# Audio tower on one core: issue orders as one list per pair, setup and border reordered, bias in fp32r

## The chip, the cores and the metric

The kernel runs on 1 core of one Trainium2 chip. The metric is the device time in microseconds of one execution. The engines are TensorE (PE; its weight loads are PEld), VectorE (DVE), ScalarE (ACT), GpSimd (POOL) and SyncE (SP, which here only issues DMAs).

## The reference

32 spectrograms of 80 x 750 are cut in 186 patches each (5952 tokens), embedded, and sent through attention and a mixture of experts. All is fp32.

```python
x = jnp.einsum('bnp,pd->bnd', patches, W) + b          # 640 -> 256, then layer norm with gamma, beta
...
scores = jnp.einsum('bhqd,bhkd->bhqk', q, k) * hs ** (-0.5)      # 16 heads of 16
p = jax.nn.softplus(scores)
p = p * p * causal
attn = p / (jnp.sum(p, axis=-1, keepdims=True) + 1e-09)
out = jnp.einsum('bhqk,bhkd->bhqd', attn, v)
h = h + (out @ w_proj.T + b_proj)                       # of layernorm(h)
...
# experts, on layernorm(h): softmax over 8, top 2, capacity 930 tokens for each expert
hmid = relu(einsum('ceh,ehi->cei', inputs_tokens, experts_inter))    # 256 -> 1024
out = einsum('cei,eih->ceh', hmid, experts_out) * inputs_weights     # 1024 -> 256, added to h
```

## The kernel before

The program has two blocks. The first works on 16 pairs of spectrograms (372 tokens a pair), the second on the 8 experts, and the block border is a barrier of all engines.

Most fp32 operands are split in two fp32r parts (high and rest), so that a product is two or three single-pass products. The ACT copies give the high parts (`x_hi`, `xt_hi`, `q_hi`, `k_hi`), the DVE subtractions the rest (`x_lo`, `xt_lo`, `q_lo`, `k_lo`). The two read the same PSUM bank one after the other. The transposes, the output projection (`p_w`, `p_bias` with `one_rows`) and the router (`wr`) are plain fp32.

A pair goes through these steps. Tokens: `x_hi`, `x_lo`, two DMAs that stack 40 more rows (`stack`), three `tok_tile` on PE (L968 is the line of `products`, which all of PE's grouped products go through), `take_tok` on ACT, and the two layer norms `front_a` to `front_d` on DVE with `guess` on ACT in between. Attention: `turn_x` (transposes, L994), `qk` four times, `values` four times, and eight units w = 0 to 7 of four heads each: `scores` on PE (L1091, L1096), `expo` on ACT (L569), `clamp` on DVE (L801), `loga` on ACT (L574), `soft` on DVE (L808), `square` on ACT (L578), `weigh` on PE (L1112). Then `take_u`, a DMA that gathers the denominators (`move_den`, L593), `divide` (L816 to L819), a DMA back (`move_rden`), `spread_rden` (L1017), `scale_heads` (L824), `project`, `residual` (L831, L834), `guess2`, `norm2`, `turn_x2` (L994), `x2t_copy`, `logits`, `top_two`, `top_exps`, `weights`, `ranks`, `read_ranks`, `places` and `lists`, the last being six indirect DMAs of POOL (L476) that write each token into its experts' lists.

PSUM: four banks hold two score units, two hold `heads_out`, and two are `work[0]` and `work[1]`. All else that PE computes goes through these two. `open_bank` (in the PE block) lets each filling of a work bank wait for the reader of the filling before it in the same bank.

Every engine issues in program order. What sets the order before is a clock of slots: a pair is 8 units, a step has a slot in quarters of a unit relative to its pair, `walk` goes over the pairs with `body`, and `do` issues the steps whose slot it is. The units themselves are written into each `body` with fixed lags (`behind`): clamp and expo at lag 0, `loga` and `soft` at 1, `square` at 2, `weigh` at 3, `scores` one ahead. The PE list is that of the diff. `turn_x2` is one step that fills `work[0]` and then `work[1]`; the fillings of these banks before it are `qk(n, 1, 0)` and `qk(n, 1, 1)` of a later pair.

The setup: SP loads the token weights into `stage` (which lies in `probs_all`), DVE splits them, SP moves parts of them to other partitions (`mel_moved`). PE and ACT begin only after all 24 steps of POOL (`pool_setup`), which make constants and clear `v`. The weights of q and k, and then those of v, are loaded into `stage` one after the other and split by DVE in `split_rest`.

The border: SP loads the weights of expert 0 once the last `weigh` is done. ACT makes `w1h0` and `w2h0` and DVE `w1l0` inside the walk, at pair index 17. In the second block POOL makes another identity (`ident2`, L1230, L1232), clears the two `got` buffers (L1235) and starts to gather (L1244).

Of the kernel before, what the change touches and what calls it, by code (L numbers as in the profile page):

```python
# [18 lines left out]
ALU = mybir.AluOpType  # L19
# [26 lines left out]
def audio_tower(nc, x, tok_w, tok_b, gamma, beta, wqk_t, wv_t, wp_t, b_proj, wr_t, b_router, w_in, w_out,  # L46
# [44 lines left out]
    with ExitStack() as ctx:  # L91
# [18 lines left out]
        assert CT * INNER == ITILES * D and CT * INNER <= RING * 4 * N  # L110
        w_here = sem("w_here")
# [4 lines left out]
        with ExitStack() as mem:  # L116
# [12 lines left out]
            ident = sb("ident", [P, P])  # L129
# [18 lines left out]
            p_bias = sb("p_bias", [P, D])  # L148
            one_rows = sb("one_rows", [P, T])
# [33 lines left out]
            u = [sb(f"u{i}", [P, 4, NP]) for i in range(2)]  # L183
            DEN_CUT = 6
# [41 lines left out]
            w_stage_free = sem("w_stage_free")  # L226
# [69 lines left out]
            def behind(i, w, lag):  # L296

                return (i, w - lag) if w >= lag else (i - 1, w - lag + UNITS)

            def do(steps, i, w, part):  # L300


                for slot, step in steps:
                    if int(4 * slot) % (4 * UNITS) == 4 * w + part:
                        behind_by = int(4 * slot) // (4 * UNITS)
                        if here(i - behind_by):
                            step(i - behind_by)

            def walk(eng, body):


                for i in range(-2, PAIRS + 3):
                    body(i)

            def keys(b, kt):

                return b * N + kt * K0
# [24 lines left out]
            def _(sp):  # L342
# [12 lines left out]
                sp.wait_ge(dve_setup, 3)  # L355
# [5 lines left out]
                def later_setup():  # L361

                    sp.dma_start(p_bias[0:1, :], b_proj).then_inc(setup_moved, 16)
                    sp.dma_start(one_rows[0:1, :], words(one_line[:, 0:T])).then_inc(setup_moved, 16)
                    sp.dma_start(p_w[:], wp_t.rearrange("(c p) n -> p c n", p=P)).then_inc(setup_moved, 16)
                    sp.wait_ge(w_stage_free, 1)
                    sp.dma_start(stage[:, 0:CT * D].rearrange("p (c n) -> p c n", c=CT),
                                 wv_t.rearrange("(c p) n -> p c n", p=P)).then_inc(w_loaded, 16)
# [11 lines left out]
                def load_x(n2, parts):  # L380

                    sp.wait_ge(xl_made, n2)
                    for cols, src in parts:
                        sp.dma_start(cols, src).then_inc(x_loaded, 16)

                def move_rden(n):

                    need(sp, inv_made, n + 1)
                    need(sp, spread_done, 4 * n)
                    for part in range(2):  # L390
                        sp.dma_start(words(rden[HEADS * part:HEADS * part + HEADS, :]),
                                     words(den_hl[:, part, :])).then_inc(rden_moved, 16)

# [10 lines left out]
                def body(i):  # L404
                    if here(i - 2):
                        store_h1(i - 2, out_pairs[i - 2])
                    if here(i - 2):
                        store_tokens(i - 2, tokens_pairs[i - 2])
                    if here(i - 1):
                        move_rden(i - 1)  # L410
                    if here(i + 2):
                        stack(2 * (i + 2) + 2)
                    if i == -2:
                        sp.dma_start(stage[:, 0:CT * 2 * D].rearrange("p (c n) -> p c n", c=CT),
                                     wqk_t.rearrange("(c p) n -> p c n", p=P)).then_inc(w_loaded, 16)
                    if here(i + 3):
# [1047 lines left out]
```

## Time and profile before

| what | value |
|---|---|
| three runs | 1276.68, 1279.45, 1285.1 us; median 1279.45 |
| the profiled execution | 1274.57 us, its span 1272.8 us |
| mean granted clock of PE | 0.868 |
| busy | PE 1105.5 us (87%), PEld 982.0 (77%), DVE 773.6 (61%), ACT 594.7 (47%), POOL 339.7 (27%) |
| pair pipeline | about 31 to 871 us of the span |
| experts | about 906 to 1272.8 us |

All times in the views are microseconds from the start of the span. An engine's idle time counts only where that engine is on the path that sets the end. The granted clock is given as a share of PE's full speed: 1.00 is the upper of its two levels (2.4 GHz), 0.50 the lower (1.2 GHz), and what lies between is a stretch with both.

### The profile page before, as it was taken

The page shows a single profiled execution, that of the slowest core. Times are in us where ns is not written, and L with a number is a line of the kernel's source. Part 1 is how long each engine was busy: PE and PEld are TensorE (multiplying, and loading weights), DVE is VectorE, ACT ScalarE, POOL GpSimd, SP SyncE. Part 2 cuts the span into 40 slices and gives each one's busy share as a digit, 9 for nine tenths or more (in the row PEclk, how much of TensorE's full clock was granted, in tenths as well). Part 3 has the DMA queues.
Part 4 walks back from the last instruction along what each step waited for, and adds up shares of the span by engine and source line. Part 5 has one row for each costly group of instructions (what it writes and reads, how often), then busy time and mean ns, then how long its engine had stood idle before and what let it go on. Part 6 is the DMA issues. An engine that isn't in the chain of part 4 may idle for free. (4 is left out here: it accounts for less than half of the span.)

```text
span 1272.8 us, 26146 instructions
## 1 busy us (share of the span) xinstructions
PE 1105.5 (87%) x10672; PEld 982.0 (77%) x10672; DVE 773.6 (61%) x2154; ACT 594.7 (47%) x1058; POOL 339.7 (27%) x256
## 2 busy tenths in 40 slices
PE   0588999999999999999999999741699999999997
PEld 0576877878878878878878777631599999999997
DVE  4467578678688688687686776542345445444541
ACT  1266656655566565565565566410224223422420
POOL 5000002202102112012021122125545545465523
PEclk9778978968888878779779889765799999999999
DMA  5311113112222221121221111031214333442422
GB/s 115 80 41 43 27 44 64 31 44 41 48 50 43 46 49 39 44 55 28 51 59 26 27 25 27 19 91 25 80 16 104 100 45 92 109 108 37 112 23 31
DMA packets 78152, 68.04 MB, mean 53 GB/s; under 512 B 34609, under 2 KB 72920, under 8 KB 77872
## 3 DMA queue, kind: packets, MB, share of 16 engines
q1 hardware_dynamic: 59024, 53.13, 15.6%
q0 software_dynamic: 17408, 12.85, 8.2%
q8 instruction: 84, 1.38, 0.5%
q10 hardware_dynamic: 1600, 0.38, 0.1%
q14 instruction: 36, 0.29, 0.1%
HBM read 36.93 MB, written 20.01 MB: 45 GB/s over the span
## 5 line engine op out<-in xcount | busy, mean ns | idle before, releaser
L476 POOL DMA_INDIRECT table<-entry,place_i x96 | 130.5, 1359 | 731.9 <-DVE place_i L915 479.0
L1091 PE MATMUL score<-qm,kh 32*128 32x116 f32 (+2 forms) x1536 | 157.9, 312 | 11.3 <-DVE probs_all L808 11.2
L1254 POOL DMA_INDIRECT out<-y,lists x64 | 115.7, 1808 | 143.8 <-DVE y L1336 133.2
L1293 ACT ACTIVATE hh<-inner 128x468 fp32r<-128x468 f32 x128 | 71.9, 561 | 171.6 <-PE inner L1382 171.6
L1091 PEld LDWEIGHTS score<-qm,kh 32*128 32x128 f32 (+1 forms) x1536 | 122.5, 203 | 32.9 <-issue 12.9
L1396 PE MATMUL rows<-w2l,hh 128*117 128x256 f32 x512 | 143.7, 281 | 0.0
L1327 DVE SCALAR_TENSOR_TENSOR hl<-inner,hh 128x468 fp32r<-128x468 f32 x128 | 82.6, 646 | 86.9 <-ACT hh L1293 86.9
L808 DVE SCALAR_TENSOR_TENSOR probs_all<-score,probs_all 128x744 f32<-128x744 f32 x128 | 118.6, 926 | 26.7 <-ACT probs_all L574 26.7
L569 ACT ACTIVATE probs_all<-score 128x744 f32<-128x744 f32 x128 | 100.6, 786 | 65.0 <-PE score L1096 65.0
L968 PE MATMUL work<-mel_wa,xa 120*124 120x256 f32 (+1 forms) x384 | 98.5, 294 | 31.4 <-DMA xb<-xa 31.4
L574 ACT ACTIVATE probs_all<-probs_all 128x744 f32<-128x744 f32 x128 | 105.0, 820 | 30.7 <-DVE probs_all L801 30.3
L1091 PE MATMUL score<-qm,kl 32*128 32x116 f32 (+2 forms) x768 | 110.3, 292 | 0.0
L578 ACT ACTIVATE probs_all<-probs_all 128x744 f32<-128x744 f32 x128 | 104.8, 819 | 1.8 <-DVE probs_all L808 1.4
L801 DVE TENSOR_SCALAR probs_all<-probs_all 128x744 f32<-128x744 f32 x128 | 73.4, 573 | 48.6 <-ACT probs_all L569 46.2
L1112 PE MATMUL heads_out<-probs_all,v 128*32 128x122 f32 (+2 forms) x3072 | 99.1, 274 | 3.9 <-ACT probs_all L578 3.9
L1112 PEld LDWEIGHTS heads_out<-probs_all,v 128*32 128x32 f32 x3072 | 74.3, 129 | 31.6 <-issue 25.4
L968 PEld LDWEIGHTS work<-mel_wa,xa 120*124 120x124 f32 (+1 forms) x384 | 72.0, 187 | 33.0 <-issue 31.3
L968 PE MATMUL work<-mel_wb,xb 120*124 120x256 f32 (+1 forms) x384 | 94.4, 283 | 0.0
L1336 DVE TENSOR_SCALAR y<-rows,lists 117x256 f32<-117x256 f32 x64 | 30.9, 483 | 101.7 <-PE rows L1396 101.7
L968 PE MATMUL work<-p_w,u 128*124 128x256 f32 x384 | 92.0, 383 | 0.0
L1396 PEld LDWEIGHTS rows<-w2l,hh 128*117 128x117 f32 x512 | 91.5, 179 | 0.0
L994 PE MATMUL work<-ident,xn 124*128 124x124 f32 x192 | 39.8, 349 | 57.4 <-DVE kl L795 27.9
(176 smaller groups left out, 2746.5 us busy)
## 6 DMA issues: line engine op xcount, KB each, us to landing
probs_all<-in_w_in SPq DMA_DIRECT2D x8, 1024.0 KB, 5.3
xraw<-in_w_out SPq DMA_DIRECT2D x8, 1024.0 KB, 7.7
out<-h SPq DMA_DIRECT2D x16, 372.0 KB
tokens<-xn SPq DMA_DIRECT2D x16, 372.0 KB
xa<-xa SPq DMA_DIRECT2D x16, 310.6 KB
xb<-xa SPq DMA_DIRECT2D x16, 310.6 KB
xraw<-in_x SPq DMA_DIRECT2D x16, 233.8 KB, 4.6
xraw<-in_x SPq DMA_DIRECT2D x16, 232.5 KB, 4.8
```

The costliest lines, as they stand in the source:

```text
L476: pool.indirect_dma_start(out=table_dram[:, :], out_offset=bass.IndirectOffsetOnAxis(ap=place_i[:T, c, k:k + 1], axis=0), in_=entry[:T, c, ...
L569: act.activation(probs[w % RING].rearrange("p (a q) -> p a q", a=2), score[:, s:s + 2, 0:2 * N], ACT.Exp, scale=SCALE).then_inc(exp_done, 1)
L574: act.activation(probs[w % RING], probs[w % RING], ACT.Ln, bias=1.0).then_inc(ln_done, 1)
L578: act.activation(probs[w % RING], probs[w % RING], ACT.Square).then_inc(square_done, 1)
L801: dve.tensor_scalar(probs[w % RING], probs[w % RING], LN_MAX, None, ALU.min).then_inc(clamp_done, 1)
L808: dve.scalar_tensor_tensor(out=a, in0=x_, scalar=SCALE, in1=a, op0=ALU.mult, op1=ALU.max).then_inc(max_done, 1)
L968: last = pe.matmul(o, lhs, rhs, start=(t == 0), stop=(t == len(terms) - 1))
L1091: last = pe.matmul(o[:, :, col:col + q1 - q0], kk[r:r + 32, ct, at + key:at + key + m], qm[r:r + 32, part, :, ct, at + q0:at + q1], start= ...
L1112: last = pe.matmul(heads_out[half][32 * j:32 * j + 32, b * N + first:b * N + last_], values_at[:, b, kt, HT * ct + 4 * half + j, :], buf[: ...
L1254: pool.indirect_dma_start(out=out[:, :], out_offset=bass.IndirectOffsetOnAxis(ap=lists_sb[b][:S, s, 0:1].bitcast(U32), axis=0), in_=y[:S, ...
L1327: dve.scalar_tensor_tensor(out=hl[a][:, t, :], in0=inner[t % 4][:, 0:HALF], scalar=0.0, in1=words(hh[a][:, t, :]), op0=ALU.max, op1=ALU.su ...
L1396: last = pe.matmul(rows[s % 2][:S, 0:D], h_[:, t, at:at + S], w_[b][:, t, :], start=(k == 0), stop=(k == 3 * ITILES - 1))
```

## The change

All five engines get one list of steps per pair, `(late, step)`: in round i the step is issued for pair i - late. Units are steps like all others, and slots, `do`, `behind` and the `body` functions are gone. `turn_x`, `turn_x2`, `xt_hi`, `xt_lo` and `x2t_copy` are cut in two steps, one for each bank. In the setup ACT makes the high parts of all weights, `qk_raw` and `v_raw` have their own place (in `u`) and are loaded at once, POOL's constants are waited for only where they are used, and DVE's constants come behind the split of the weights. Behind the walk ACT and DVE convert the first expert's weights; `ident` lives through both blocks, and DVE clears `got`. The bias of the projection is split in two fp32r rows, multiplied with two rows of ones.

```diff
+            def walk(steps):
+                first, last = min(late for late, _ in steps), max(late for late, _ in steps)
+                for i in range(first, PAIRS + last):
+                    for late, step in steps:
+                        if here(i - late):
+                            step(i - late)
...
-            p_bias = sb("p_bias", [P, D])
-            one_rows = sb("one_rows", [P, T])
+            p_bias = sb("p_bias", [P, D], F32R)
+            one_rows = sb("one_rows", [P, T], F32R)
...
+                sp.dma_start(qk_raw, wqk_t.rearrange("(c p) n -> p c n", p=P)).then_inc(qk_w_loaded, 16)
+                sp.dma_start(v_raw, wv_t.rearrange("(c p) n -> p c n", p=P)).then_inc(v_w_loaded, 16)
                 sp.wait_ge(own, 3)
...
+                    (16, lambda n: move_rden(n)),
+                    (13, lambda n: stack(2 * n + 2)),
+                    (12, lambda n: load_x(n)),
+                    (16, lambda n: store_h1(n, out_pairs[n])),
+                    (16, lambda n: store_tokens(n, tokens_pairs[n])),
...
-                act.wait_ge(pool_setup, 24)
+                act.wait_ge(patch_w_loaded, 16 * 2)
+                act.activation(mel_wa[:MELS], stage[:MELS, :].rearrange("p (f d) -> p f d", f=TAPS),
+                               ACT.Copy).then_inc(mel_hi_made, 1)
+                act.activation(mel_wb[:MELS], stage[:MELS, :].rearrange("p (f d) -> p f d", f=TAPS),
+                               ACT.Copy).then_inc(mel_hi_made, 1)
```

ACT's new list, in short (late in brackets): expo 5 (3), q_hi 0 (2), loga 5 (3), expo 6 (3), k_hi 0 (2), take_u 0 (3), loga 6, square 4, expo 7, square 5, loga 7, square 6 (3), expo 0 (2), guess2 (4), loga 0 (2), square 7 (3), top_exps (5), take_tok 0, 1 (1), square 0 (2), take_u 1, move_den (3), guess 0 (1), take_v 0, expo 1, take_v 1, q_hi 1, k_hi 1, loga 1, expo 2 (2), x_hi 0 (0), x2t_copy 0 (4), loga 2, expo 3 (2), x_hi 1 (0), x2t_copy 1 (4), guess 1 (1), square 1, 2, loga 3, expo 4 (2), xt_hi 0, 1 (1), loga 4, square 3 (2).

DVE's new list: xt_lo 1 (1), soft 4 (2), x_lo 0 (0), clamp 5 (2), scale_heads 3 (3), q_lo 0 (1), soft 5, clamp 6 (2), k_lo 0 (1), x_lo 1 (0), soft 6 (2), places (5), clamp 7 (2), residual (3), soft 7 (2), clamp 0 (1), top_two (4), soft 0 (1), weights (4), norm2 (3), front_a, front_b (0), clamp 1 (1), divide (2), q_lo 1, k_lo 1, soft 1, clamp 2 (1), front_c (0), read_ranks (4), soft 2 (1), scale_heads 0 (2), clamp 3 (1), front_d (0), scale_heads 1, 2 (2), soft 3, clamp 4 (1), xt_lo 0 (0).

PE's, before and after:

```diff
                 steps = [
-                    (-8.25, lambda n: tok_tile(n, 0)),
-                    (-7.5, lambda n: tok_tile(n, 1)),
-                    (-7.0, lambda n: tok_tile(n, 2)),
-                    (-3.0, lambda n: turn_x(n)),
-                    (-2.25, lambda n: qk(n, 0, 0)),
-                    (-2.25, lambda n: qk(n, 0, 1)),
-                    (-1.0, lambda n: values(n, 0, 0)),
-                    (-1.0, lambda n: values(n, 0, 1)),
-                    (-0.5, lambda n: values(n, 1, 0)),
-                    (-0.5, lambda n: values(n, 1, 1)),
-                    (1.0, lambda n: qk(n, 1, 0)),
-                    (1.75, lambda n: qk(n, 1, 1)),
-                    (12.0, lambda n: spread_rden(n, (0,))),
-                    (12.0, lambda n: spread_rden(n, (1,))),
-                    (12.5, lambda n: spread_rden(n, (2,))),
-                    (12.5, lambda n: spread_rden(n, (3,))),
-                    (14.75, lambda n: project(n, 0)),
-                    (14.75, lambda n: project(n, 1)),
-                    (14.75, lambda n: project(n, 2)),
-                    (18.25, lambda n: turn_x2(n)),
-                    (18.75, lambda n: logits(n)),
-                    (23.0, lambda n: ranks(n)),
+                    (1, lambda n: tok_tile(n, 2)),
+                    (3, lambda n: weigh(n, 5, v[n % 2])),
+                    (3, lambda n: weigh(n, 6, v[n % 2])),
+                    (3, lambda n: weigh(n, 7, v[n % 2])),
+                    (2, lambda n: values(n, 0, 0)),
+                    (2, lambda n: values(n, 0, 1)),
+                    (2, lambda n: scores(n, 1)),
+                    (2, lambda n: values(n, 1, 0)),
+                    (2, lambda n: values(n, 1, 1)),
+                    (2, lambda n: qk(n, 1, 0)),
+                    (2, lambda n: qk(n, 1, 1)),
+                    (2, lambda n: scores(n, 2)),
+                    (5, lambda n: ranks(n)),
+                    (4, lambda n: turn_x2(n, 0)),
+                    (2, lambda n: scores(n, 3)),
+                    (4, lambda n: turn_x2(n, 1)),
+                    (3, lambda n: spread_rden(n, (0,))),
+                    (2, lambda n: weigh(n, 0, v[n % 2])),
+                    (3, lambda n: spread_rden(n, (1,))),
+                    (3, lambda n: spread_rden(n, (2,))),
+                    (2, lambda n: scores(n, 4)),
+                    (2, lambda n: weigh(n, 1, v[n % 2])),
+                    (2, lambda n: weigh(n, 2, v[n % 2])),
+                    (1, lambda n: turn_x(n, 0)),
+                    (1, lambda n: turn_x(n, 1)),
+                    (2, lambda n: scores(n, 5)),
+                    (1, lambda n: qk(n, 0, 0)),
+                    (3, lambda n: spread_rden(n, (3,))),
+                    (2, lambda n: weigh(n, 3, v[n % 2])),
+                    (2, lambda n: scores(n, 6)),
+                    (1, lambda n: qk(n, 0, 1)),
+                    (3, lambda n: project(n, 0)),
+                    (2, lambda n: scores(n, 7)),
+                    (3, lambda n: project(n, 1)),
+                    (3, lambda n: project(n, 2)),
+                    (2, lambda n: weigh(n, 4, v[n % 2])),
+                    (1, lambda n: scores(n, 0)),
+                    (4, lambda n: logits(n)),
+                    (0, lambda n: tok_tile(n, 0)),
+                    (0, lambda n: tok_tile(n, 1)),
                 ]
```

The border:

```diff
+                walk(steps)
+                act.wait_ge(w_here, 32)
+                act.wait_ge(scores_done, UNITS * PAIRS)
+                act.activation(w1h0, w1, ACT.Copy).then_inc(w_hi, 1)
+                act.activation(w2h0, w2, ACT.Copy).then_inc(w_hi, 1)
...
-                pool.memset(ident2[:], 0.0).then_inc(id_made, 1)
-                pool.affine_select(out=ident2[:], in_=ident2[:], compare_op=ALU.not_equal, fill=1.0, base=0,
-                                   pattern=[[-1, P]], channel_multiplier=1).then_inc(id_made, 1)
-                for b in range(2):
-                    pool.memset(got[b][:], 0.0).then_inc(got_clear, 1)
...
+                for b in range(2):
+                    dve.memset(got[b][:], 0.0).then_inc(got_clear, 1)
```

## Rows read from the trace of the kernel before

**Rows 1.** Stages: PE, PEld, DVE, ACT, POOL busy, PE clock, DMA share, GB/s.

```profile
127.40:762.20 634.80, 597.45 (x6687) 516.49 (x6687) 474.94 (x1504) 383.76 (x713) 97.24 (x72) 0.84 0.20 42
762.20:871.50 109.30, 74.56 (x780) 61.84 (x778) 59.77 (x243) 42.76 (x74) 25.39 (x18) 0.75 0.19 43
...
906.04:1272.80 366.76, 357.60 (x2418) 337.78 (x2416) 161.13 (x236) 111.15 (x172) 174.05 (x119) 0.99 0.32 68
```

**Rows 2.** The same columns, for stretches of one pair.

```profile
401.80:405.10 3.30, 0.54 (x4) 0.34 (x4) 3.20 (x11) 1.70 (x4) 0.00 (x0) 1.00 0.04 7
...
406.20:420.20 14.00, 14.00 (x150) 11.57 (x146) 12.55 (x39) 8.98 (x16) 0.00 (x0) 0.52 0.40 97
...
401.80:449.80 48.00, 45.24 (x515) 39.26 (x515) 36.43 (x119) 29.72 (x55) 7.73 (x6) 0.86 0.20 46
```

**Rows 3.** Waits, 127.4 to 762.2: waiter, awaited, us in total, times, longest.

```profile
DVE h L831 <- PE work L968: 42.1, 13, 4.7
...
DVE probs_all L801 <- ACT probs_all L569: 34.2, 17, 2.5
...
PE work L994 <- DVE kl L795: 27.4, 13, 2.4
...
DVE h L834 <- PE work L968: 17.9, 13, 1.5
...
PE work L994 <- DVE qm L789: 9.5, 13, 0.7
```

**Rows 4.** PE's timeline: start, duration, instruction, [idle before <-releaser].

```profile
56.68 0.39 PE L968 MATMUL work<-v_wh,xth 128*128 128x256 f32 x1 [0.88 <-DVE qm L789]
...
410.29 0.68 PE L1091 MATMUL score<-qm,kh 32*128 32x116 f32 x4
...
412.44 0.97 PE L1017 MATMUL work<-rden,pick 128*128 128x372 f32 x2
...
424.11 0.43 PE L1091 MATMUL score<-qm,kh 32*128 32x116 f32 x4
...
425.39 0.59 PE L968 MATMUL work<-p_bias,one_rows 128*124 128x256 f32 x2
425.83 1.89 PE L968 MATMUL work<-p_w,u 128*124 128x256 f32 x8
...
434.75 0.28 PE L968 MATMUL work<-v_wl,xth 128*128 128x256 f32 x1
434.87 0.28 PE L968 MATMUL work<-v_wh,xth 128*128 128x256 f32 x1
```

**Rows 5.** Timeline of ACT, DVE and ACT's DMA queue in one pair.

```profile
446.36 1.03 ACT L548 ACTIVATE qm<-work,even_odd 128x372 fp32r<-128x372 f32 x2
...
449.32 1.11 DVE L789 SCALAR_TENSOR_TENSOR qm<-work,even_odd,qm 128x372 fp32r<-128x372 f32 x2
...
450.79 0.56 ACTq L593 DMA_DIRECT2D den<-u  x1
...
454.57 0.19 DVE L816 TENSOR_SCALAR den_eps<-den 96x62 f32<-96x62 f32 x1
```

**Rows 6.** Timeline of the setup.

```profile
21.26 1.95 ACT L511 ACTIVATE xa<-xraw 80x994 fp32r<-80x994 f32 x2 [19.17 <-POOL token_id L469]
...
24.05 0.74 SPq L378 DMA_DIRECT2D xb<-xa  x1
...
31.35 0.55 PE L968 MATMUL work<-mel_wa,xa 121*124 121x256 f32 x1 [31.35 <-DMA xb<-xa]
```

**Rows 7.** Timeline of the last pair's drain and of the border.

```profile
824.90 0.53 ACTq L593 DMA_DIRECT2D den<-u  x1
...
832.51 0.19 DVE L816 TENSOR_SCALAR den_eps<-den 96x62 f32<-96x62 f32 x1 [8.73 <-DMA den<-u]
...
888.14 3.55 POOL L1235 MEMSET got<- 128x2048 f32 x2
892.58 1.12 POOL L1244 DMA_INDIRECT got<-tokens,lists  x1 [0.90 <-POOL got L1235]
```

More of the change, by code:

```diff
@@ L918, in _ @@
                 steps = [
-                    (-12.75, lambda n: n and x_lo(n, 0)),
-                    (-12.0, lambda n: n and x_lo(n, 1)),
-                    (-6.0, lambda n: front_a(n)),
-                    (-5.5, lambda n: front_b(n)),
-                    (-5.0, lambda n: front_c(n)),
-                    (-3.25, lambda n: front_d(n)),
-                    (-2.75, lambda n: xt_lo(n)),
-                    (-1.25, lambda n: q_lo(n, 0)),
-                    (-1.0, lambda n: k_lo(n, 0)),
@@ new lines, in _ @@
+                    (2, lambda n: soft(n, 4)),
+                    (0, lambda n: n and x_lo(n, 0)),
+                    (2, lambda n: clamp(n, 5)),
+                    (3, lambda n: scale_heads(n, (3,))),
+                    (1, lambda n: q_lo(n, 0)),
+                    (2, lambda n: soft(n, 5)),
+                    (2, lambda n: clamp(n, 6)),
+                    (1, lambda n: k_lo(n, 0)),
+                    (0, lambda n: n and x_lo(n, 1)),
+                    (2, lambda n: soft(n, 6)),
@@ new lines, in _ @@
+                    (5, lambda n: places(n)),
+                    (2, lambda n: clamp(n, 7)),
+                    (3, lambda n: residual(n)),
+                    (2, lambda n: soft(n, 7)),
+                    (1, lambda n: clamp(n, 0)),
+                    (4, lambda n: top_two(n)),
+                    (1, lambda n: soft(n, 0)),
+                    (4, lambda n: weights(n)),
+                    (3, lambda n: norm2(n)),
+                    (0, lambda n: front_a(n)),
+                    (0, lambda n: front_b(n)),
@@ new lines, in _ @@
+                    (1, lambda n: clamp(n, 1)),
+                    (2, lambda n: divide(n)),
+                    (1, lambda n: q_lo(n, 1)),
+                    (1, lambda n: k_lo(n, 1)),
+                    (1, lambda n: soft(n, 1)),
+                    (1, lambda n: clamp(n, 2)),
+                    (0, lambda n: front_c(n)),
+                    (4, lambda n: read_ranks(n)),
+                    (1, lambda n: soft(n, 2)),
+                    (2, lambda n: scale_heads(n, (0,))),
+                    (1, lambda n: clamp(n, 3)),
@@ L961, in _ @@
                 split_rest()
-                walk(dve, body)
+                constants()
+                dve.wait_ge(w_loaded, 16 * 4)
+                walk(steps)
+                dve.wait_ge(w_hi, 1)
+                dve.tensor_tensor(w1l0, w1, words(w1h0), ALU.subtract).then_inc(w_lo, 1)
             @block.tensor
```

361 lines of the change are left out of this document (157 added, 204 removed).

## Prediction

> **What bounds the kernel now.** I read the stretches by stage first. Most of the time is in the pair pipeline: 634.8 us from 127.4 to 762.2, which is 13 pairs, so 48.83 us a pair. TensorE (PE) is busy 94% of it, but at a mean granted clock of 0.84 [rows 1]. The experts behind it run 357.6 of 366.8 us busy at 0.99; the diff leaves their loops alone, so I move nothing there. Between the two lie 109.3 us in which the last pair drains, and the border from 871.5 to 906.0 [rows 1].
>
> Then one pair in close stretches [rows 2]. From 401.8 to 405.1 PE is busy only 0.54 us. In the 14.0 us from 406.2 its granted clock is 0.52, that is, nearly all at the lower of the two levels, though PE is busy without a break. The pair as a whole has 45.24 us of PE work in 48.0 and 36.43 of VectorE (DVE).
>
> Then the waits over the 13 pairs [rows 3]. PE waits in one place: `turn_x2`, whose second half fills the work bank that `qk(n,1,1)` filled just before it, so that it has to wait until DVE has done `k_lo` (27.4 us, 13 times), and whose first half waits likewise for `q_lo` (9.5 us, 13 times). That is 2.84 us a pair, and behind it comes the half clock. DVE has slack: its three largest waits sum to 42.1 + 34.2 + 17.9 = 94.2 us, 7.2 a pair. So its own work with the gaps inside its chains is 48.83 - 7.2 = 41.6 us a pair at most. Its busy time, 36.4, is the lower bound. Between them I take 38.7: the smaller waits of the same view that are left out above are some 3 us a pair.
>
> **What a pair costs when nothing waits.** First the price of the half clock. One `scores` step took 2.15 us at the lower level (410.29 to 412.44) and 1.28 at the upper (424.11 to 425.39) [rows 4], a factor of 0.6. The 14 us of rows 2 would then be 8.4: the half clock costs 5.6 us a pair (bounds 0 and 7). The bias products: each is two fp32 passes, 0.44 us (425.39 to 425.83). In fp32r one pass of 256 columns follows the next after 0.12 us (434.75 to 434.87) [rows 4]. Three a pair save 3 x 0.32 = 0.96 us (bounds 0 and 1.3). PE's floor is thus 45.24 - 5.6 - 0.96 = 38.7 us. DVE's is 38.7 too. The two become equal, and neither can go lower.
>
> **The new lists.** PE's list alternates the banks: `values` 0, `values` 1, `qk` 0, `qk` 1, `ranks` 1, `turn_x2` 0, `turn_x2` 1, `spread` 0, 1, 0, `turn_x` 0, 1 and so on, with a `scores` or `weigh` between most of them. I followed one round, step after step with the durations of the timeline. The old stop is gone, but three short ones come in its place.
> - `ranks` fills bank 1, with only one `scores` step between it and `qk(n,1,1)`. From the end of `qk(n,1,0)` the readers need 1.03 (two copies on ScalarE, ACT), 1.1 (`q_lo`) [rows 5] and some 0.5 (`k_lo`), 2.6 in all. PE has 1.1 + 1.28 = 2.4 to fill. Wait about 0.3.
> - The second `turn_x2` needs `read_ranks`, which DVE issues only behind `k_lo`, `soft`, `clamp` and `front_c` (0.5 + 0.85 + 0.5 + 1.5). Wait about 0.6.
> - `spread` 1 needs `x2t_copy(n,1)`, which ACT issues behind an `x_hi` of 1.0. Wait about 0.5.
>
> `q_lo`, `k_lo`, `scale_heads` and `proj_taken` arrive before their next bank filling, by 0.2 to 1.5 us. On DVE, `front_a` waits 0.6 for the last token tile and `front_b` 0.4 for ACT's guess. With hand-overs of 0.1 us my walk closes after 40.5 us. The sum of the waits is bounded by 0 (P = 38.7) and by the 2.84 of before put on top of the floor (P = 41.5).
>
> **Does the clock stay up?** The stop of 2.1 us (27.4 / 13), with one of 0.7 (9.5 / 13) close before it [rows 3], was followed by the half clock in every pair. A single gap of 0.88 us before 56.68 was not [rows 4]. The new waits of 0.6 and 0.5 us lie within 2.5 us of each other, among narrow products. That is between the two. Where it falls, 14 us at the half level hold other work than before (`scores`, `qk`, projection) but at the same factor, so they cost 5.6 us: P = 46. I take it that it falls in one pair of four: 40.5 + 0.25 x 5.6 = 41.9 us.
>
> The Trainium skill has a rule that speaks against this change: "TensorE: Matmul & The Clock Gate", section "A second HAM failure mode: psum-queue depth-cycling", says that PE going idle briefly and often while it cycles through PSUM banks makes the clock swing between the two levels. The trace agrees in kind, since a stop of some 2.8 us at two bank openings brings 14 us of half clock [rows 2, 3]; whether shorter stops do, no row shows. By that rule the fall would come in every pair, the second rival below.
>
> **Setup.** PE starts at 31.35, when the stacked `xb` of pair 0 has landed; its issue was at 24.05 [rows 6]. What held that issue was ACT, which waited for all 24 steps of GpSimd (POOL) until 21.26 before it did `x_hi(0)` [rows 6]. Now ACT starts with the two copies of the token weights when these land at about 6.0 (2 x 1.9, like its weight copies of this size), then `x_hi(0)` (1.95), end at 11.8. DVE's `mel_wl` ends at 10.3; SP issues the four weight moves (4.2 us) and then the stack, at 14.5 to 16.1. With the same 7.3 us to landing PE starts at 22.5, about 9 us earlier. The extra loads of 768 KB ahead in SP's queue are in that. The norm chain of pair 0 is 1.6 us shorter, as `x_lo(1)` goes behind it. Together 10.6 us (bounds 4 and 12). The rest of the setup (constants, splits, memsets) lies on DVE between 13 and 23 us, while PE is doing the first tiles until about 29.7. It costs nothing; without that cover it would be up to 8 us.
>
> **Filling.** The first two pair intervals take 77.9 us before (49.5 to 127.4). They fill with the same steps and stop at the same openings. I take 5 us a round off, less than the 6.9 of a full round since less of each list is there: 10 us (bounds 0 and 15).
>
> **Draining and border.** From the last `turn_x` to the end of the last `weigh` it is 61 us before. New: 17 for the rest of that round, 31 for the next (no tiles, no front), 2 for three `weigh` steps, so 50 (-10.6; bounds -15 and 0). Behind it the chain is as before, through the copy of the denominators, which took 7.6 us there [rows 7]. `norm2` of the last pair now stands behind `top_two` and `weights` of the one before, but loses the 2.3 us `w1l0` ahead of it: zero. The places of the last pair but one come some 6 us later, their six indirect DMAs end later, and `weights` of the last pair waits for them: +4.5 us (bounds 0 and 6). At the border POOL made an identity and cleared `got` (3.55 us) before the first gather at 892.58, from 885.7 on [rows 7]. Now DVE clears the first half of it in 1.8 us, beside the list load that lands at 888.3: -4.3 us. The copies of the first experts' weights move behind the walk, under the 12 us of the last list DMAs: nothing.
>
> **The sum.** 1274.6 (the profiled execution; span 1272.8) - 10.6 - 10 - 10.6 + 4.5 - 4.3 = 1243.6, less 13 x (48.83 - P). With P = 41.9 that is 90.1, so 1153.5. The median of the runs shown, 1279.45, lies 4.9 above the profiled one: 1158.4, say 1158.
>
> **Rivals.** All with the 4.9 added.
> - The clock never falls. For it: no single new wait is over 0.6 us. Against: hand-overs that I have left out, and three waits close together. P = 40.5, time 1140. Chance 0.25.
> - The clock falls in every pair, as by the skill's rule above. For it: it did so each time before. Against: the stop is half as long. P = 46, time 1212 at the most, 1205 if PE's lower idle time gives 0.6 a pair back. Chance 0.18.
> - Slower than before: `divide` now stands in DVE's list right where the copy of the denominators lands. ACT can issue that copy 4.8 us into PE's round (behind the last `weigh` and `take_u`). In the steady state `den_eps` began 3.8 us after the issue and did not wait [rows 5], which gives 8.6, against 8.1 at which DVE arrives. At the drain it took 7.6 us, with indirect DMAs beside it [rows 7]. If it takes that each time, DVE stands until 12.4, with `q_lo`, `k_lo`, `soft` and `front_c` queued behind, `ranks` comes 3.4 us later, and the clock falls for half as long again as in rows 2 (20.5 us, costing 8.2): P = 52.1 and time 1291. It decides from P = 51.2 on, where the sum is again 1274.6; with the lower bound of the setup's gain it is 1298. Chance 0.05.
> - Likeliest: some pairs fall, 1158. Chance 0.52. Its own range is 1145 to 1185.
>
> **Range and chances.** 1132 takes in the first rival with a floor of 40; 1205 takes in most of the second. A measurement tells about 1% (12.8 us) from no change. Faster by more 0.95 (the first, the second and the likeliest), within it 0.02 and slower 0.03 (the third, split).
>
> **What would show it.** Right: stretches of the steady state give 40.5 to 43 us a pair, PE's wait for `kl` before `turn_x2` is gone, waits of under 0.7 us before `ranks`, `turn_x2` and `spread`, mean clock over 0.93, DVE busy over 85%; the bias products are 3 a pair in one pass; PE's first product at 21 to 24 us; the first gather some 3 us behind the border. Wrong: a wait for `den` on DVE in every pair, 14 us half-clock stretches in most pairs, or a pair over 46 us. If the clock is at 1.0 and a pair still takes over 43, then DVE's work is larger than the 38.7 that I took.

## The result, and the profile after

After: 1243.48 us (four runs, 1237.22 to 1247.89), beside 1281.28 for the kernel before on the same chip: a ratio of 0.970 with a 95% interval of 0.965 to 0.976. The forecast was 1158, its range 1132 to 1205. The sign was right, but the gain is 3% where I had 9.5%. The profiled execution took 1241.12 us, its span 1239.4. Medians here and below are over all runs of a kernel, while a ratio and its interval leave out runs in the chip's slower state (one run of the kernel before, in the set of r4 and e11 to e13, took 5042.78 us), so a ratio can differ a little from the quotient of two medians.

The stages of the kernel after, in the columns of [rows 1]:

```profile
0.00:39.20 39.20, 7.92 (x50) 7.77 (x51) 21.23 (x55) 11.95 (x15) 16.95 (x28) 0.92 0.57 141
39.20:107.86 68.66, 61.56 (x736) 52.96 (x735) 46.55 (x109) 46.69 (x85) 0.00 (x0) 0.85 0.15 38
107.86:717.81 609.95, 568.30 (x6637) 485.54 (x6636) 461.99 (x1481) 386.19 (x713) 87.11 (x66) 0.86 0.20 45
717.81:835.45 117.64, 74.93 (x775) 60.99 (x773) 60.69 (x268) 44.37 (x76) 31.34 (x24) 0.69 0.18 40
835.45:871.60 36.15, 3.29 (x16) 2.92 (x17) 9.33 (x7) 2.82 (x4) 23.34 (x17) 0.50 0.29 76
871.60:1239.40 367.80, 358.44 (x2418) 338.50 (x2416) 161.08 (x236) 111.15 (x172) 173.71 (x118) 0.99 0.32 68
```

The third row is 13 pairs, 46.92 us each, where before took 48.83 and the forecast was 41.9. To see which term failed I cut four executions at the same marks, all of them starts: ACT's first `xth` copy (`xt_hi`) of a pair, the last `place_i`, the first `inner` product of the experts. The last two columns are runs of the next section, with one and two repairs.

| stretch, us | before | forecast | after | e1 | e11 |
|---|---|---|---|---|---|
| start to first `xth` | 50.4 | 39.8 | 39.8 | 39.9 | 40.0 |
| to the third | 78.2 | 68.2 | 68.1 | 70.1 | 71.8 |
| 13 pairs | 634.7 | 544.7 | 610.0 | 565.2 | 543.3 |
| last `xth` to last `place_i` | 108.0 | 101.9 | 117.6 | 92.7 | 87.4 |
| to the first `inner` | 34.8 | 30.5 | 36.2 | 34.4 | 34.4 |
| experts | 366.8 | 366.8 | 367.8 | 366.9 | 367.7 |

Setup and filling came out to 0.1 us in this execution. For the filling that is luck in part: the same kernel took 72.4 us for it in r2 (mean granted clock 0.78, here 0.85), a gain of 5.8 us and not of 10. The pairs miss by 65 us, the drain by 16, the border by 6. What is new is in the view of waits (waiter, awaited, total, times, longest); of the kernel after, first VectorE (DVE) over the whole span and over the 13 pairs, then TensorE (PE) over the 13 pairs:

```profile
DVE entry L870 <- DMA table<-entry,place_i: 87.2, 15, 11.3
...
DVE entry L870 <- DMA table<-entry,place_i: 65.4, 11, 11.3
...
PE work L973 <- ACT v L548: 32.1, 19, 8.4
PE work L999 <- DVE rank L892: 4.5, 7, 1.0
PE work L1023 <- ACT x2t L586: 2.9, 7, 1.2
PE work L973 <- DVE kl L795: 0.9, 3, 0.3
```

Of PE's 27.4 us for `kl` [rows 3] 0.9 are left, as forecast. In their place stands a DVE wait that no pair had before. `weights(n)` writes `entry`, which the six indirect DMAs of `lists(n-1)` read, so it waits until these have landed. In the kernel before, the two stand far apart (its timeline, DVE):

```profile
389.39 0.17 DVE L915 TENSOR_TENSOR place_i<-place,over 124x6 uint32<-124x6 f32 x1
...
425.13 0.23 DVE L870 TENSOR_TENSOR entry<-tope,trec 124x3 f32<-124x3 f32 x2
```

That is 35.7 us (not the 42 that I wrote down for e2 below) for some 10 us of POOL's issues and the landing. In the list after, `weights(4)` follows `places(5)` closely (timeline of one pair, DVE, POOL and PE):

```profile
247.78 0.17 DVE L915 TENSOR_TENSOR place_i<-place,over 124x6 uint32<-124x6 f32 x1
...
248.84 1.31 POOL L467 DMA_INDIRECT table<-entry,place_i  x1 [36.34 <-DVE place_i L915]
...
257.10 1.30 POOL L467 DMA_INDIRECT table<-entry,place_i  x1 [0.30 <-issue]
...
260.02 0.23 DVE L870 TENSOR_TENSOR entry<-tope,trec 124x3 f32<-124x3 f32 x2 [4.56 <-DMA table<-entry,place_i]
...
266.15 0.44 PE L973 MATMUL work<-xth,qk_wh 128*128 128x372 f32 x1 [1.73 <-ACT v L548]
```

DVE stands 4.56 us at 260.02. `front_b`, `norm2` and `clamp` are queued behind it, ACT waits for DVE's variances and makes its `v` copies late, and PE stands for these (32.1 us over the 13 pairs, where before it stood for `kl`).

### The profile page after: what moved, and what is told of

The parts are those of the page before. It is cut to its first block and busy times, and to the rows that moved or that the text cites. A ratio compares the mean times of both kernels' runs of the same rounds, so it can differ in the third digit from the quotient of the medians.

```text
span 1239.4 us, 26085 instructions
## 1 busy us (share of the span) xinstructions
PE 1074.4 (87%) x10624; PEld 948.7 (77%) x10624; DVE 760.9 (61%) x2154; ACT 603.2 (49%) x1062; POOL 332.4 (27%) x252
## 5 line engine op out<-in xcount | busy, mean ns | idle before, releaser
L1102 PE MATMUL score<-qm,kh 32*128 32x116 f32 (+2 forms) x1536 | 150.2, 300 | 3.9 <-DVE probs_all L808 2.6
L1102 PEld LDWEIGHTS score<-qm,kh 32*128 32x128 f32 (+1 forms) x1536 | 116.5, 193 | 32.4 <-issue 20.7
L973 PE MATMUL work<-mel_wa,xa 120*124 120x256 f32 (+1 forms) x384 | 103.9, 306 | 22.2 <-DMA xb<-xa 22.2
L1102 PE MATMUL score<-qm,kl 32*128 32x116 f32 (+2 forms) x768 | 105.9, 281 | 0.0
L973 PE MATMUL work<-mel_wb,xb 120*124 120x256 f32 (+1 forms) x384 | 102.3, 301 | 0.0
L973 PEld LDWEIGHTS work<-mel_wa,xa 120*124 120x124 f32 (+1 forms) x384 | 79.5, 207 | 22.3 <-issue 22.2
L1123 PEld LDWEIGHTS heads_out<-probs_all,v 128*32 128x32 f32 x3072 | 71.0, 127 | 26.1 <-issue 21.1
L1123 PE MATMUL heads_out<-probs_all,v 128*32 128x122 f32 (+2 forms) x3072 | 86.9, 268 | 3.4 <-ACT probs_all L565 3.4
L1246 POOL DMA_INDIRECT got<-tokens,lists x64 | 72.3, 1130 | 50.9 <-DMA lists<-table 28.3
L801 DVE TENSOR_SCALAR probs_all<-probs_all 128x744 f32<-128x744 f32 x128 | 69.7, 545 | 22.7 <-ACT probs_all L556 22.4
```

Source lines behind the costliest of these rows:

```text
L973: last = pe.matmul(o, lhs, rhs, start=(t == 0), stop=(t == len(terms) - 1))
L1102: last = pe.matmul(o[:, :, col:col + q1 - q0], kk[r:r + 32, ct, at + key:at + key + m], qm[r:r + 32, part, :, ct, at + q0:at + q1], start= ...
L1123: last = pe.matmul(heads_out[half][32 * j:32 * j + 32, b * N + first:b * N + last_], values_at[:, b, kt, HT * ct + 4 * half + j, :], buf[: ...
```

## The experiments

Each kernel's median and ratio are against the kernel before on the same chip, which had medians of 1274.93 (e1 to e4), 1276.65 (r2, e5, e7, e8), 1269.39 (r3, e6, e9, e10) and 1283.13 (r4, e11 to e13). Unless it says otherwise a kernel starts from the one after.

**e1: two entry buffers.**

```diff
-            place_i = sb("place_i", [P, 2, TILES], U32)
-            entry = sb("entry", [P, 2, TILES, 2])
+            place_i = [sb(f"place_i{i}", [P, 2, TILES], U32) for i in range(2)]
+            entry = [sb(f"entry{i}", [P, 2, TILES, 2]) for i in range(2)]
...
-                    need(dve, listed, n * (16 * 2 * TILES))
+                    need(dve, listed[n % 2], n // 2 * (16 * 2 * TILES))
```

> The changed kernel with entry and place_i twice, one for even and one for odd pairs, and one semaphore each, so that weights(n) waits for the lists of pair n-2 and not of n-1. Theory A (the wait of DVE before L870 for the list DMAs, 87.2 us over 15 pairs, stands in the critical cycle, and its late hot_b, norm2, front and take_v drag PE and its clock along): the wait is gone, a pair takes 41 to 43 us in place of 46.9, DVE's wait is under 5 us in all, and the time is 1155 to 1185 us, 5 to 7% under the changed kernel. Theory B (the pair is bound by PE at half clock and its short stops at the bank openings, and DVE's wait only fills slack): the wait is gone but DVE waits elsewhere, the time stays within 1% of the changed kernel, 1235 to 1250.

Measured: 1169.7 us, ratio 0.917 [0.908, 0.926], as theory A said; its span is 70.3 us shorter than after's. The steady state of e1 (13 pairs, 43.48 us each), its waits there, and one pair's timeline:

```profile
109.92:675.13 565.21, 541.88 (x6637) 463.44 (x6636) 467.74 (x1480) 388.44 (x712) 86.74 (x66) 0.90 0.22 48
...
DVE den_eps L817 <- DMA den<-u: 26.6, 13, 3.2
...
PE work L974 <- DVE kl L796: 14.2, 12, 2.3
...
252.47 0.17 DVE L916 TENSOR_TENSOR place_i<-place,over 124x6 uint32<-124x6 f32 x1
...
259.93 0.24 DVE L871 TENSOR_TENSOR entry<-tope,trec 124x3 f32<-124x3 f32 x2
```

`entry` still follows `place_i` by 7.5 us, now without a wait. Of the 70.3 us, 44.7 come from the pairs and 24.9 from the drain, where the wait stood four times (21.8 us). The wait for `den` is new: in the kernel after, DVE stood for it only twice, 2.0 us over the whole span, since the wait for the lists came first and hid it.

**e2: the same edit in the kernel before**, the control.

> The same doubling in the kernel before. There weights(n) comes 42 us behind places(n-1), and DVE waited for the list DMAs once, 2.8 us, in the drain of the last pair. Theory A: within 0.5% of before, 0 to 3 us less. If the doubling helped here by more than 1%, then it does something other than take the wait away.

Measured: 1268.99, ratio 0.992 [0.987, 0.997]. The buffers are worth 0.3 to 1.3% where the wait does not occur (there it occurs once, 2.8 us, in the drain), against 5.5% in the new lists (0.917 over 0.970). The 0.5% of theory A lies in that interval; what the rest would be, no run shows.

**e4: `weights(n)` moved behind `front_b`, one buffer.**

```diff
-                    (4, lambda n: weights(n)),
...
                     (0, lambda n: front_b(n)),
+                    (4, lambda n: weights(n)),
```

> The changed kernel with one step of DVE's list moved: weights (late 4) from behind soft 0 to behind front_b, three steps and some 6 us later, entry as in the changed kernel. Nothing else differs. Theory A: the wait for the list DMAs (5.8 us a pair) shrinks to under 1.5 us in the steady state and the time falls nearly as far as with two entries, to 1160 to 1195 us. Theory B: within 1% of the changed kernel. A third reading, that the later hot_b makes ranks late on PE, would make it slower than with two entries by 1 us a pair or more.

Measured: 1207.71, ratio 0.946 [0.938, 0.955], 44.34 us a pair. DVE's wait in it over the whole span, then over the 13 pairs:

```profile
DVE entry L870 <- DMA table<-entry,place_i: 36.5, 11, 8.9
...
DVE entry L870 <- DMA table<-entry,place_i: 7.9, 7, 3.1
```

In the 13 pairs distance alone takes the wait from 65.4 to 7.9 us (0.6 a pair, as theory A said), and their time falls by 33.5 us. The drain gains nothing: 28.6 us of the wait are left in it, and it takes 117.9 us, as in the kernel after. That is why the whole time misses theory A's 1160 to 1195 us. The mechanism is thus the distance from `places` to `weights`, and the buffer is the better cure.

**e3, e5, e8: the bias alone.** In e3 `p_bias` and `one_rows` are plain fp32 again; e5 is the same on two entry buffers; e8 is the kernel before with the fp32r bias.

```diff
-            p_bias = sb("p_bias", [P, D], F32R)
+            p_bias = sb("p_bias", [P, D])
```

> The changed kernel with p_bias and one_rows as fp32 again, both rows of the split bias kept, so that the three bias products of a pair take two passes each. By the rows of before it is 0.32 us a product, 0.96 us a pair of PE work. Theory A (DVE sets the pair, since it stands for 5.8 us): less than half of 15 us comes back, 0 to 8 us slower than the changed kernel. Theory B (PE sets it): 12 to 20 us slower.

> Two entries as in e1, and the bias products in fp32 again (two passes each), which is 0.96 us of PE work a pair more at full clock. With two entries a pair takes 43.5 us, PE is busy 96% of it and DVE 83%. Theory A (there PE sets the pair): 12 to 20 us slower than e1. Theory C (a cycle through both engines sets it, in which the projection has slack): 0 to 8 us slower.

> The kernel before with the bias in fp32r alone (split in two rows, as in the changed kernel). There PE is busy 94% of a pair and DVE has 8 us of slack. Theory A: 0.96 us a pair, 10 to 16 us less than before. Theory B (the projection is off the path): within 5 us of before.

Measured: e3 1246.44 (0.980 [0.971, 0.990]) at 46.93 us a pair, the same as after; e5 1183.11 (0.926 [0.918, 0.934]) at 44.44, 0.96 more than e1; e8 1268.94 (0.994 [0.990, 0.998]), 7.7 us under its base, between my two theories (10 to 16, and within 5). One product of e5, then of after (PE timelines):

```profile
202.07 0.59 PE L974 MATMUL work<-p_bias,one_rows 128*124 128x256 f32 x2
```

```profile
245.78 0.36 PE L973 MATMUL work<-p_bias,one_rows 128*124 128x256 f32 x1
```

The term of 0.96 us a pair holds where PE sets the pair (e5 against e1), and shows nothing in the pair while DVE stands for the lists (e3). That e5 gives it to the last digit is luck: the kernel of e1 itself took 43.48 us a pair here and 43.74 in r3 below.

**r2: the kernel after again**, as base of that set.

> The changed kernel unchanged, as the base of the runs beside it on the same chip. Both theories: 1235 to 1250 us.

Measured: 1245.98, ratio 0.975 [0.966, 0.984], 46.95 us a pair.

**e7: e1 with `divide` behind `k_lo` of half 1.** It was to take DVE's wait for `den` away.

```diff
-                    (2, lambda n: divide(n)),
...
                     (1, lambda n: k_lo(n, 1)),
+                    (2, lambda n: divide(n)),
```

> Two entries as in e1, and divide moved in DVE's list from behind clamp 1 to behind k_lo 1, two steps later. In e1 DVE waits 2.0 us a pair for the copy of the denominators with q_lo and k_lo queued behind it, and PE waits 1.1 us a pair for k_lo before ranks, and the clock falls soon after in most pairs. If that wait brings the falls: DVE's wait for den is under 0.3 us, PE's for k_lo under 0.4 us a pair, half-clock time falls by a third or more and the time is 15 to 45 us under e1. If the falls come of the narrow products there with or without the wait: within 10 us of e1. A new wait of PE for rden before spread 0 may take its place, up to 1 us a pair.

Measured: 1204.32, ratio 0.945 [0.939, 0.951], about 35 us slower than e1, where I had it 15 to 45 us faster. A miss. The waits for `den` and `kl` are gone from the pairs, and TensorE stands less than in e1 (1.70 us a pair against 1.79), but look at the timeline and the stretches of one pair in e7 (the column before the last two is the granted clock):

```profile
240.64 0.43 PE L1103 MATMUL score<-qm,kh 32*128 32x116 f32 x4 [0.88 <-DVE probs_all L809]
242.81 0.77 PE L1000 MATMUL work<-ident,xn 124*128 124x124 f32 x3 [0.71 <-DVE rank L893]
...
246.00:250.00 4.00, 4.00 (x69) 3.17 (x68) 2.79 (x6) 1.46 (x2) 0.00 (x0) 0.50 0.41 121
```

There are two stops of 0.88 and 0.71 us, 2.2 us apart, and the clock is at its lower level for 12.7 us a pair. (Time at the lower level is twice the stretch times one less the mean clock: before 15.6, after 13.1, e1 8.7. The views give the clock to 0.01, so each of these is good to about 0.5 us.) At the 0.4 us that each us of lower clock costs, e7's 4.0 us over e1 are 1.6 of the 1.75 us by which its pair is longer: nearly all of the loss is the clock. The second stop is not what brings it, though. In the trace of e7 the clock falls 0.6 to 2.3 us behind the end of the stop of 0.88 in 12 of the 13 pairs, in ten of these before the second stop is over, and in three pairs the second stop is only 0.17 to 0.25 us long.

**e9, e10: TensorE's order around `ranks`, on two entry buffers.** `ranks` stands behind the scores of bank 3 and `turn_x2` of half 1 behind `weigh(0)`; e10 has the edit of e6 too.

```diff
-                    (5, lambda n: ranks(n)),
                     (4, lambda n: turn_x2(n, 0)),
                     (2, lambda n: scores(n, 3)),
-                    (4, lambda n: turn_x2(n, 1)),
+                    (5, lambda n: ranks(n)),
                     (3, lambda n: spread_rden(n, (0,))),
                     (2, lambda n: weigh(n, 0, v[n % 2])),
+                    (4, lambda n: turn_x2(n, 1)),
+                    (2, lambda n: scores(n, 4)),
```

> Two entry buffers, and in TensorE's list ranks(n) stands behind the scores of bank 3, turn_x2 of half 1 behind weigh(0), the scores of bank 4 behind that: the same work, with a filling of 1 to 2 us more between VectorE's k_lo and its reader. Theory (what is left of the pair above the floor are TensorE's short stops for VectorE's k_lo, 1.1 us a pair, and the clock that falls after them, 8.7 us a pair at half rate, 0.4 us each): the waits for kl fall below 0.3 us a pair, the clock falls in fewer pairs (half rate under 5 us a pair), the pair takes 40.5 to 42 us, the kernel 1130 to 1150. Rival (the stops only move: what TensorE gains it stands still at the next bank, and short stops lower the clock as much as long ones, as with the division moved behind k_lo): the clock still falls in every pair, 43 to 45.5 us a pair, 1163 to 1205 us.

> The two edits together, two entry buffers under both: the ratio to the kernel before is the product of the two ratios over that of the base, within 0.5%. By the theories of both runs 1130 to 1152 us; by their rivals 1167 to 1210.

Measured: 1176.64 (0.927 [0.924, 0.930]) and 1173.7 (0.925 [0.923, 0.927]); e1 beside them (r3) 1178.02. A miss, as the rival said. Whether the two ratios multiply stays untested, since e6 and r3 have no ratio in this set. PE's waits in e9:

```profile
PE score L1103 <- DVE probs_all L809: 9.0, 14, 0.7
PE work L1000 <- DVE qm L790: 7.6, 7, 1.4
```

The 14.2 us for `kl` came back as 16.6 us for two other products of DVE. So the stops came of DVE's being late, and moving TensorE's steps only moved them.

**e6: GpSimd clears `got` again, on two entry buffers** (r3: its base; r4: once more).

```diff
                 for b in range(2):
-                    dve.memset(got[b][:], 0.0).then_inc(got_clear, 1)
+                    pool.memset(got[b][:], 0.0).then_inc(got_clear, 1)
```

> Two entry buffers, and GpSimd clears got again at the border, as in the kernel before. Theory (a small gather's issue on GpSimd is stretched by a large VectorE operation beside it): the first gather stands behind the two clears of 3.55 us each, finds no VectorE operation of that size beside it, and takes 1.1 us again in place of 4.4; the border is within 2 us of the one with VectorE's clears, so 1169 us give or take 4. Rival (the first gather behind the border is slow by itself, or VectorE's clears were a real gain of the 4.3 us that I forecast): the first gather still takes over 3 us and the kernel is 4 to 7 us slower, 1173 to 1176.

> The kernel with two entry buffers once more, as the base of this set: 1169 us (1163 to 1175), 43.5 us a pair, TensorE at half clock for 8 to 9 us of each.

> Two entry buffers and GpSimd's clears once more, as the base of this set: 1163 to 1170 us, ratio 0.912 to 0.920; the first gather takes 1.1 us and the experts' first product comes 20.9 us behind the last list DMA's issue, in place of 24.1 with VectorE's clears.

First POOL and DVE at the border of the kernel after, then in e6:

```profile
836.51 2.49 POOL L467 DMA_INDIRECT table<-entry,place_i  x1 [7.34 <-DVE place_i L915]
...
854.22 4.38 POOL L1246 DMA_INDIRECT got<-tokens,lists  x1 [5.26 <-DVE got L1358]
...
835.53 2.29 DVE L967 TENSOR_TENSOR big<-probs_all,big 128x2048 fp32r<-128x2048 f32 x1
...
853.71 1.76 DVE L1358 MEMSET got<- 128x2048 f32 x1 [0.38 <-issue]
855.39 2.23 DVE L1359 TENSOR_TENSOR w2l<-xraw,big 128x2048 fp32r<-128x2048 f32 x1
```

```profile
762.93 2.49 POOL L467 DMA_INDIRECT table<-entry,place_i  x1 [0.54 <-issue]
...
775.88 3.56 POOL L1264 MEMSET got<- 128x2048 f32 x2 [2.41 <-POOLq L117]
779.62 1.12 POOL L1247 DMA_INDIRECT got<-tokens,lists  x1 [0.18 <-POOL got L1264]
...
761.96 2.28 DVE L968 TENSOR_TENSOR big<-probs_all,big 128x2048 fp32r<-128x2048 f32 x1
```

With DVE's clears the first gather starts early but takes 4.38 us: it ends at 858.60, 0.98 behind the end of DVE's `w2l`. Behind POOL's own clears (3.56 for both, not each as I had written) it takes 1.12. From the last `place_i` to the first `inner` it is 31.2 us in e6 and r4, 34.4 in e1. In the whole time 3 us do not show: e6 and r4 gave 1167.24 and 1169.09 (r4: 0.908 [0.897, 0.918]), e1 and r3 1169.7 and 1178.02 (r3 lies 3 us outside what I had written for it), with spreads of 10 to 22 us. For e6 and r3 there is no interval.

**e11 to e13: the store of the tokens.** What held DVE for `den` in e1? SP, ACT's queue and DVE in e1's timeline:

```profile
263.68 0.26 SPq L406 DMA_DIRECT2D tokens<-xn  x1
...
265.41 0.56 ACTq L581 DMA_DIRECT2D den<-u  x1
...
271.56 0.19 DVE L817 TENSOR_SCALAR den_eps<-den 96x62 f32<-96x62 f32 x1 [2.69 <-DMA den<-u]
```

The copy takes 6.15 us, with a store of 372 KB issued 1.7 us ahead of it. In all 13 pairs of e1 the store comes 1.7 to 3.3 us ahead of the copy, and the copy is there 7.6 to 8.5 us after the store's issue: the later it follows the store, the shorter it takes itself (6.65 to 4.67 us). In the kernel before, the store of the pair of [rows 5] came 9.9 us ahead of the copy, which was there after 3.8. In the drain of [rows 7] it came 1.1 us ahead, and the copy took 7.6 (SP's timeline of before):

```profile
440.91 0.26 SPq L402 DMA_DIRECT2D tokens<-xn  x1
...
823.81 0.26 SPq L402 DMA_DIRECT2D tokens<-xn  x1
```

e11 is e1 with the store moved; e12 adds e6's edit, e13 that of e9 and e6.

```diff
                     (16, lambda n: move_rden(n)),
+                    (17, lambda n: store_tokens(n, tokens_pairs[n])),
...
-                    (16, lambda n: store_tokens(n, tokens_pairs[n])),
```

> Two entry buffers, and SP's store of the tokens of pair n behind the return of the denominators of pair n+1 in place of 1.7 us ahead of their copy. Theory (the copy stands behind the 372 KB of the store on the DMA engines): the copy takes under 4 us, VectorE's wait for den falls from 2.05 to under 0.5 us a pair, and the pair from 43.5 to 42 to 43; 1150 to 1165 us. Rival 1 (the copy is slow for another reason): the wait stays at 1.5 to 2.5 us a pair and the time at 1169 give or take 5. Rival 2 (as with the division moved back): the wait goes, VectorE's chains shift, TensorE makes other short stops and the clock falls in every pair; 44 to 45.5 us a pair, 1176 to 1204.

> Store later and GpSimd's clears together, on two entry buffers: the ratio of e11 less 3 us, so 1147 to 1162 by the theory of e11, 1163 to 1168 or 1173 to 1201 by its rivals.

> The same with TensorE's ranks behind the scores of bank 3 and turn_x2 of half 1 behind weigh(0). There the kl wait was gone already, with no gain, since TensorE stopped for probs_all (0.7 us a pair) and qm (0.6) instead, both from VectorE, which stood 1.9 us a pair for den. Theory (these stops come from that stand): with the stand gone they fall below 0.3 us each, the clock falls in fewer pairs, 41 to 42.5 us a pair, 1135 to 1155 us. Rival (they come from the order of VectorE's own list): they stay, 43 us a pair, 1160 to 1172 us.

Measured: e11 1144.28 (0.894 [0.885, 0.904]), e12 1144.71 (0.893 [0.885, 0.900]), e13 1147.75 (0.894 [0.886, 0.902]). The same pair in e11, its steady state, and PE's waits there:

```profile
261.09 0.56 ACTq L581 DMA_DIRECT2D den<-u  x1
...
264.46 0.18 DVE L817 TENSOR_SCALAR den_eps<-den 96x62 f32<-96x62 f32 x1
...
111.72:654.99 543.27, 526.82 (x6637) 451.37 (x6636) 467.73 (x1479) 385.57 (x712) 87.11 (x66) 0.94 0.22 50
...
PE work L1000 <- DVE rank L893: 8.3, 12, 0.7
PE work L1024 <- ACT x2t L587: 4.4, 8, 1.5
```

The copy is there within 3.4 us, DVE's wait for it is gone from the pairs, and so is PE's wait for `kl`; the pair takes 41.79 us. The theory held, against both rivals. e7 had removed the same DVE wait by moving its reader, and lost; here the cause of the wait went. The border of e12 is 3.2 us shorter than that of e11 (31.2 against 34.4), which again does not show in the whole time. e13, at 41.84 us a pair, came in its forecast range, but only half of its theory did: PE's stop for `qm` is gone, that for `probs_all` stays at 7.3 us over the 13 pairs (0.56 a pair, forecast under 0.3). Against e11 the reordered `ranks` are without worth. e11 and e12 are the fastest kernels of the study.

## Why the prediction was wrong

**The step that failed first** is where I followed one round with only PE's bank openings and the handovers between ACT and DVE in it. I priced `weights(15)` waiting for the lists of the pair before (+4.5 us) in the drain alone, though the same two steps stand as close in every round. It is 65.4 us of wait in the 13 pairs (11 times) and 21.8 in the drain (4 times), and its removal gives back 70.3 us of span. None of my rivals had it: the slower one put the stand of DVE on the `den` copy. With this wait gone, e1's 1169.7 us lie inside the forecast range. Of its 5.0 us a pair, 3.4 come back (46.92 to 43.48).

**The second** is the 0.5 us for `divide`: I took the copy's 3.8 us from a row before [rows 5] as its price, without asking what would be in flight beside it in the new order. It measured 2.05 us a pair (26.6 / 13) in e1, and its cure gives 24.7 us of span (1169.1 to 1144.4). In the kernel after it was hidden behind the first wait, so it comes on top only once that is cured. The sign of it was in a row that I showed: the same copy took 7.6 us in the drain [rows 7], which I laid to the indirect DMAs. The store of the tokens had been issued 1.1 us ahead of it there. The rival with `den` named the right wait and was right that a busy neighbour delays the copy, but it took the wrong neighbour and a price too high.

**The border** (-4.3) measured +1.4. The clears did go to DVE in 1.76 us each, and the first gather starts 5.26 us behind the last list DMA in place of 8.98, a gain of 3.7. But 3.3 go into the gather itself, 4.38 us in place of 1.12; 1.2 into the first list DMA, which takes 2.49 us beside DVE's `w1l` subtraction (L967), now behind the walk; and 0.7 lie between the gather's end and the first `inner`. e6 shows 3.2 us of that, with the clears on POOL. In my sum the weights' move behind the walk was "nothing".

**The drain** was forecast at 101.9 us; it took 117.6, 92.7 without the wait for the lists, and 87.4 with the store behind the copy. There the forecast was too long by 14.5. Of these, 4.5 are the term for the lists, which two buffers take away, and 3.7 the copy (7.6 us there, 3.9 in e11's drain). Another 2.8 are the wait for the lists that the kernel before had in its own drain, which I kept in the base and added to. The stretch from `den_eps` to the last `x2t` copy is 3.7 us shorter (26.2 to 22.5), for a cause that stays open. The term of -10.6 up to the last `weigh` came out only with two buffers: 60.7 us before, 59.7 after, 49.8 in e1.

**What held.** Setup -10.6 was met, and so was filling -10 in the execution shown, not in r2. PE's wait for `kl` before `turn_x2` went, and the bias gave its 0.96 us where PE sets the pair. With the two missed costs removed, the steady state is close to the one forecast: 41.79 us a pair against 41.9, standing for `ranks`/`rank` 0.64 us and for `x2t` 0.34 where I had 0.3 + 0.6 and 0.5, with a half clock of 5.0 us a pair where one fall of 14 us in four pairs gives 3.5. So the floor of 38.7 was sound: in e11 PE is busy 40.5 us a pair (526.82 / 13), 2.0 of them owed to the lower clock at 0.4 us for each of its 5.0. That the two sums agree to 0.1 us is luck in part: the stops are 1.27 us a pair where I had 1.8 with the hand-overs, and the clock costs 2.0 where I had 1.4.

**The clock** was forecast as falling in one pair of four. In the kernel after it fell nearly as long as before (13.1 us a pair against 15.6), so of the forecast's own signs of failure two came true: stretches of half clock, and a pair over 46 us. The Trainium skill's rule in "TensorE: Matmul & The Clock Gate", section "A second HAM failure mode: psum-queue depth-cycling", agrees best with e7, where a fall comes behind a short stop in each pair. But neither does a stop of this length decide by itself, since one of 0.88 us had no fall behind it [rows 4], nor does the sum of the stops: TensorE stood 1.70 us a pair in e7 with 12.7 us of lower clock, 1.79 in e1 with 8.7, 1.01 in e13 with 6.7 and 1.27 in e11 with 5.0. What does decide stays open here.

## What to carry to other kernels

When an order of steps is rewritten, list for every buffer its last reader and its next writer, DMAs among them, and write down the distance in the new order; a distance that shrank from 35.7 us to 7.5, where the transfer needs 12, is a wait in every round, not only at the end. Ask the same of a small copy on the critical chain: what large store is issued just ahead of it. And where an engine stands, look for the cause before you move the step that waits. Moving the waiting step gave 36 us in e4, about half of what the second buffer gave, and cost 35 us in e7, where it made new stops though the wait was gone.

## What the runs showed of the hardware

- A small copy pays for a large store issued ahead of it on another queue. 23 KB from ACT's queue took at most 3.8 us [rows 5] and 3.4 us (e11) alone, 6.15 us in e1 and 7.6 in the drain of the kernel before, 1.7 and 1.1 us behind a store of 372 KB from SP's. In the 13 pairs of e1 it landed 7.6 to 8.5 us after the store's issue. The Trainium skill has it in "DMA: Bandwidth & Descriptors", section "Queues, rings and completion order": an increment of a semaphore lands only after the earlier writes of that DMA engine, across its queues. The trace agrees, but does not tell this order from a plain sharing of the DMA engines. The rule has no price in it; it would have pointed me to the store.
- An indirect DMA of POOL that begins beside a DVE subtraction of 128 x 2048 does not finish before that has ended. Most of `lists` and of the gathers took 1.07 to 1.31 us alone. One that began beside L968 in e6 took 2.49 and ended at 765.42, 1.18 behind DVE's end at 764.24; the one before it, which had begun at 761.09, ahead of that subtraction, was done in 1.30 us beside it. The first gather (4.38 us, ending 0.98 behind `w2l`) began beside the clear of `got`, 1.17 us before `w2l` did; at its usual 1.12 us it would have been done by then, so the clear held it too (an estimate from these rows). The Trainium skill has this in "SBUF — State Buffer", section "SBUF: two separate sides", for a DVE operation in a 2-port mode: GpSimd then can't write descriptors until DVE gives up the port pair that they share. For an operation with two SBUF inputs it gives the lock only against a GpSimd operation that reads SBUF. The trace agrees in kind, here with fp32 subtractions and a clear; which of the two cases they are, no run shows.
- In e7 the granted clock fell 0.6 to 2.3 us behind a stop of 0.88 us in 12 of 13 pairs, though TensorE was busy 96% of these pairs (565.93 of 588.00 us). In the kernel before, a stop of 0.88 us at 56.68 had no fall behind it until 75.6.
